# The deep stage's loop over layers, written out in line

**Profile.** The page is one execution under the profiler, slowest core; times in us unless marked ns, Lnnn a source line. Parts: engine busy times, 40 slices in busy tenths (PEclk is TensorE's granted clock), DMA queues, the critical chain, the costliest instruction groups (busy, mean ns, idle before and its releaser), DMA issues. The chain is left out here.

```text
span 4865.1 us, 172713 instructions
## 1 busy us (share of the span) xinstructions
PE 4276.7 (88%) x70208; PEld 3382.3 (70%) x70208; DVE 4016.8 (83%) x6281; ACT 3049.4 (63%) x5515; POOL 2776.0 (57%) x1392
## 2 busy tenths in 40 slices
PE   5797799999578999989999999899989999999995
PEld 4565487787557777777777777777777777777774
DVE  5334799999689998989888989989999899898983
ACT  3365333333156777777777777777777777777763
POOL 0222566666266666656666666666666666666661
PEclk9699799999789999999999999999999999999997
DMA  1233000000122324333333233332333323333232
GB/s 49 86 131 123 0 1 0 0 0 0 36 54 62 72 63 93 69 73 68 77 85 70 59 75 81 80 71 63 71 87 77 69 59 75 86 72 74 61 69 56
DMA packets 239188, 303.61 MB, mean 62 GB/s; under 512 B 93940, under 2 KB 129272, under 8 KB 237944
## 3 DMA queue, kind: packets, MB, share of 16 engines
q1 hardware_dynamic: 223192, 247.08, 22.3%
q0 software_dynamic: 15264, 46.14, 3.0%
HBM read 50.37 MB, written 28.84 MB: 16 GB/s over the span
## 5 line engine op out<-in xcount | busy, mean ns | idle before, releaser
L2094 POOL TENSOR_TENSOR raw<-raw,rs 128x1024 f32<-128x1024 f32 x384 | 792.0, 2063 | 985.3 <-DVE rs L1933 628.8
L2086 POOL TENSOR_TENSOR spare<-raw,table 128x1024 f32<-128x1024 f32 x384 | 914.3, 2391 | 261.9 <-DVE raw L1912 251.1
L1905 DVE TENSOR_TENSOR raw<-raw,table 128x1024 f32<-128x1024 f32 x384 | 772.1, 2011 | 55.0 <-POOL spare L2086 53.4
L1779 ACT ACTIVATE raw<-shared 128x512 f32<-128x512 f32 x768 | 463.3, 603 | 309.8 <-PE shared L1559 285.8
L1557 PE MATMUL shared<-wqkv_lo,xT_hi 128*128 128x512 f32 x1152 | 559.8, 486 | 38.9 <-DVE xT_lo L1942 30.1
L1899 DVE TENSOR_REDUCE ss<-spare 128x16 f32<-128x1024 f32 x384 | 466.3, 1215 | 135.2 <-ACT spare L1784 134.6
L1912 DVE TENSOR_TENSOR raw<-raw,spare 128x1024 f32<-128x1024 f32 x384 | 551.0, 1435 | 13.2
L1612 PE MATMUL trn<-ident,raw 128*128 128x128 f32 x3072 | 483.7, 280 | 15.8 <-POOL raw L2094 3.9
L1558 PE MATMUL shared<-wqkv_hi,xT_lo 128*128 128x512 f32 x1152 | 470.4, 408 | 0.0
L1559 PE MATMUL shared<-wqkv_hi,xT_hi 128*128 128x512 f32 x1152 | 469.9, 408 | 0.0
L1784 ACT ACTIVATE spare<-shared 128x512 f32<-128x512 f32 x768 | 462.2, 602 | 1.8 <-DVE ss L1899 1.8
(11 more groups left out here) (203 smaller groups left out, 9740.4 us busy)
## 6 DMA issues: line engine op xcount, KB each, us to landing
Vw<-V SPq DMA_DIRECT2D x1344, 128.0 KB
xs<-X SPq DMA_DIRECT2D x144, 128.0 KB, 2.4
Vw<-V SPq DMA_DIRECT2D x192, 64.0 KB
e_plain<-in_L_ffn_W SPq DMA_DIRECT2D x16, 704.0 KB, 4.7
split_hi<-e_high POOLq DMA_DIRECT2D x16, 704.0 KB, 5.9
split_lo<-e_low POOLq DMA_DIRECT2D x16, 704.0 KB, 7.0
wqkv_hi<-split_hi POOLq DMA_DIRECT2D x30, 256.0 KB, 3.2
wqkv_lo<-split_lo POOLq DMA_DIRECT2D x30, 256.0 KB, 3.3
```

The source lines that it names most:

```text
L1905: dve.tensor_tensor(x, x, table[:, part, 0, k][:, None, :].to_broadcast([P, H, HD]), ALU.mult).then_inc(cos_part, 1)
L2086: pool.tensor_tensor(dst, src, by[:, None].to_broadcast([P, H, 2, 32]), ALU.mult).then_inc(sin_part, 1)
L2094: pool.tensor_tensor(x, x, rs[:, at:at + H][:, :, None].to_broadcast([P, H, HD]), ALU.mult).then_inc(rotated, 1)
```

**Starting point.**

| what | value |
|---|---|
| median of 3 runs | 4855.63 us (4854.26 to 4864.38) |
| the profiled execution's own time | 4866.69 us |
| its span | 4865.1 us |
| PE busy | 4276.7 us (88%) |
| DVE busy | 4016.8 us (83%) |
| ACT busy | 3049.4 us (63%) |
| POOL busy | 2776.0 us (57%) |
| instructions | 172713 |

**Task.**

```python
x = _layernorm(x + _L0_attn_ref(...), axis=-1)
x = _layernorm(x + _L0_ffn_ref(...), axis=-1)
x = _layernorm(x + _L1_attn_ref(...), axis=-1)
x = _layernorm(x + _L1_ffn_ref(...), axis=-1)

def _L1_ffn_ref(x, Wqkv, q_scale, k_scale, Wo, ln_g, ln_b, W1, b1, W2, b2):
    for i in range(DEPTH):        # DEPTH = 6
        x = attn_layer(shift_tokens(x), Wqkv[i], q_scale[i], k_scale[i], Wo[i]) + x
        x = ffn_layer(shift_tokens(x), ln_g[i], ln_b[i], W1[i], b1[i], W2[i], b2[i]) + x
    return x
```

**Change tried.** The hardware loops over layers go, on all five engines, and SyncE's inner loops with them. The program that builds the kernel loops instead, so that all 48 pairs are laid out one behind the other, with constants where registers stood. Operations, their order on each engine, buffers and semaphores stay as they were.

```diff
 # SyncE
-            with sp.Fori(0, DEPTH - 1) as l:
-                with sp.Fori(2, GROUP - 2) as i:
-                    body(Pair(l, i))
-                body(Pair(l, GROUP - 2))
-                body(Pair(l, GROUP - 1))
-                body(Pair(l + 1, 0))
-                body(Pair(l + 1, 1))
-                load_ffn(l + 1)
-            with sp.Fori(2, GROUP - 2) as i:
-                body(Pair(DEPTH - 1, i))
-            body(Pair(DEPTH - 1, GROUP - 2))
-            body(Pair(DEPTH - 1, GROUP - 1))
+            for l in range(DEPTH):
+                for i in range(GROUP):
+                    if l > 0 or i > 1:
+                        body(Pair(l, i))
+                    if l > 0 and i == 1:
+                        load_ffn(l)
 # TensorE, and ScalarE, VectorE and GpSimd likewise
-            with pe.Fori(0, DEPTH - 1) as l:
-                for i in range(2, GROUP):
-                    body(Pair(l, i))
-                body(Pair(l + 1, 0))
-                body(Pair(l + 1, 1))
-            for i in range(2, GROUP):
-                body(Pair(DEPTH - 1, i))
+            for l in range(DEPTH):
+                for i in range(GROUP):
+                    if l > 0 or i > 1:
+                        body(Pair(l, i))
```

**Predicted.** TensorE and VectorE together were taken to bound the deep stage. 4855.6 us less 23.1 for the four jumps, nothing for registers, gave 4832.5, leaned down to 4831 us, range 4815 to 4846.

**After the run.** Change in run time: -0.46%.

The changed kernel takes 4834.13 us (median of 5, 4833.70 to 4836.86) against 4856.44 us before: ratio 0.9954, 95% interval 0.9942 to 0.9966, 22.3 us by the medians. The profiled execution of the changed kernel took 4835.1 us; that of the kernel before lay 10 us above its median, so differences between those two traces come out larger than the median's.

The account below looks back on a forecast made before the run.

Parts of the forecast that it names:

- The jump: Four pairs with the jump back take 305.05 us together, 281.96 at 70.49 each; the whole 23.1 us lies on the path.
- leaving the loop: Entering and leaving the hardware loop: left out of the 23.1 us sum, may add a few us.
- The registers: Register instructions in the loop's pairs cost nothing on the path (70.47 us with constants, 70.50 with registers); no gain booked.
- The way to the other side: Straight code fetched less smoothly: 3.51 us gap in each of 40 pairs, 140 us added, about 4973 us; slower 0.07.
- the loop's turns were read anew: Instruction queue's 8.80 MB against 172713 instructions: code is fetched either way, so longer code should not load DMA engines more.

**Why the time came out as predicted, and the reason only in part.**

**The cause.** The 22.3 us come from two engines. TensorE's jump back to the loop's start cost 11 to 14 us: the four pairs that contain it take 305.0 and 301.5 us in two traces of the kernel before, 302.0 with TensorE alone in its loop, 290.6 in the changed kernel and 290.2 with TensorE alone in line. The rest comes with VectorE's loop, in which a register instruction, 40 to 64 ns long, stands between two waits in 240 places. With VectorE alone in its loop the ratio to the kernel before is 0.9992 (0.9983 to 1.0001), with all engines in line 0.9954 (0.9942 to 0.9966). With TensorE in line already, VectorE in line too lowers the ratio from 0.9966 (0.9953 to 0.9978) to 0.9947 (0.9934 to 0.9961), 9 us by the ratios; these two intervals overlap a little, but the slowest execution with both in line took 4835.5 us and the fastest with TensorE alone 4841.1. With both in line and ScalarE, GpSimd and SyncE still looping, the kernel takes 4833.0 us; with all five in line, 4834.1. So these two engines carry the whole gain.

**The time: right.** 4831 us was predicted and 4834.1 measured, inside the range of 4815 to 4846; a gain of about 25 us was forecast, 22.3 came. That it came so close is in part luck: one step took too much and another too little, as follows.

**The jump: right in kind, too large.** The prediction compared the four pairs with a jump with an ordinary pair (70.49 us) and booked the whole surplus, 23.1 us. That step took too much: trace against trace the four pairs give back 14.4 us, and 10.9 us against a second trace of the kernel before. The first pair of a layer is long by itself, at 72.5 to 72.9 us in line, since TensorE waits there 1.22 us for GpSimd, which has just issued two loads of the feed-forward's weights (0.64 and 0.54 us), and 1.70 us for VectorE. While TensorE stood at the jump for 3.51 us, these waits ran out unseen behind it. The right comparison was a pair at the same place in a layer without a jump, and the kernel before had one: the first pair behind the loop, 72.8 us in both kernels. Against that the four surpluses add up to 13.9 us. That also shows that leaving the loop costs nothing, where the prediction allowed for a few us. Entering it may cost some: with one jump in place of four, the first pair behind the entry took 74.45 us against 72.85 in line.

**The registers: wrong.** The prediction held that register instructions cost nothing on the path that sets the end, since a pair in line took 70.47 us and one in the loop 70.50. This step failed. One pair of each kind can't tell: in line the same pair took 70.05 us in the changed kernel, the one in the loop 69.83 in the second trace of the kernel before. Nor were the two alike, with granted clocks of TensorE of 0.93 and 0.98. The register instructions cost VectorE 0.11 us ahead of each maximum's subtraction and 0.09 us in each square-root iteration, 24 us of idle time in all: 23.5 and 10.8 us ahead of these operations in the kernel before, 6.6 and 3.3 in the changed one. With the first of five turns in line and the other four in two turns of two layers, so that 32 of 40 pairs keep registers and one jump of four is left, 20.1 and 9.2 us are there: this goes by the registers and not by the jumps. With VectorE alone in its loop the idle time is back to the tenth and the kernel took 4854.6 us, although its first pairs took 72.7 us, as without a jump. The trace before held these 23.5 and 10.8 us, with next to no releaser, among VectorE's operations, though not on its page. What was over-booked on the jump and what was missed on the registers nearly cancelled.

**The way to the other side did not happen.** The prediction feared that straight code might be fetched with gaps. It isn't: in the pairs that were in the loop no idle time of TensorE without a releaser is longer than 1.74 us, and such gaps stood in the kernel before too; its instruction queue moved 8.55 MB against 8.80. That bears out the prediction's reading that the loop's turns were read anew.

**How VectorE's loss reaches the end: as TensorE's busy time.** Take the 35 pairs between the first block of the feed-forward and the loop's end that hold no jump. TensorE is idle in them for 200.7 us in both traces of the kernel before and for 201.8 in the changed one; its busy time is what falls, from 2289.7 and 2279.5 to 2268.2 us. With VectorE alone in its loop it is busy 2289.1 us, with TensorE and VectorE in line 2269.8. The sums over these 35 windows, in this order:

```profile
sum 2490.40, PE 2289.68 PEld 1817.21 DVE 2248.77 ACT 1860.87 POOL 1593.95; mean PE 65.42 PEld 51.92 DVE 64.25 ACT 53.17 POOL 45.54
sum 2480.20, PE 2279.47 PEld 1809.24 DVE 2248.82 ACT 1860.60 POOL 1596.52; mean PE 65.13 PEld 51.69 DVE 64.25 ACT 53.16 POOL 45.61
sum 2469.93, PE 2268.15 PEld 1804.52 DVE 2252.34 ACT 1860.40 POOL 1627.86; mean PE 64.80 PEld 51.56 DVE 64.35 ACT 53.15 POOL 46.51
sum 2486.93, PE 2289.06 PEld 1815.62 DVE 2249.83 ACT 1859.94 POOL 1596.21; mean PE 65.40 PEld 51.87 DVE 64.28 ACT 53.14 POOL 45.61
sum 2465.98, PE 2269.79 PEld 1804.80 DVE 2253.78 ACT 1861.15 POOL 1594.55; mean PE 64.85 PEld 51.57 DVE 64.39 ACT 53.18 POOL 45.56
```

The granted clock of TensorE, as a mean over the 35 windows, is 0.973, 0.980, 0.988, 0.974 and 0.985, in the same order. Over all the traces, TensorE is busy 2279.5 to 2289.7 us in these pairs where VectorE loops and 2268.2 to 2274.8 where it stands in line. One stretch that shows the difference: the third product of a group takes 0.39 us at the granted clock of 1.00 (2.4 GHz), as here in the changed kernel

```profile
2396.28 0.50 PE L1551 MATMUL shared<-wqkv_lo,xT_hi 128*128 128x512 f32 x1
2396.62 0.39 PE L1552 MATMUL shared<-wqkv_hi,xT_lo 128*128 128x512 f32 x1
2396.85 0.39 PE L1553 MATMUL shared<-wqkv_hi,xT_hi 128*128 128x512 f32 x1
```

and 0.63 us in the same place of the kernel before, where the granted clock over these products is 0.50 (1.2 GHz). Ahead of them TensorE had idled 1.71 and 2.12 us, against 0.95 and 1.95 in the changed kernel:

```profile
2403.03 0.80 PE L1557 MATMUL shared<-wqkv_lo,xT_hi 128*128 128x512 f32 x1
2403.62 0.63 PE L1558 MATMUL shared<-wqkv_hi,xT_lo 128*128 128x512 f32 x1
2404.05 0.63 PE L1559 MATMUL shared<-wqkv_hi,xT_hi 128*128 128x512 f32 x1
```

In those 35 pairs such slow third products, of 0.55 us or more, number 40 and 34 in the two traces of the kernel before, 42 with TensorE alone in line and 51 with VectorE alone in its loop, but 22 in the changed kernel, 26 with TensorE alone in its loop and 27 with TensorE and VectorE in line. Most of the difference stands in the feed-forward's products (12, 13, 19 and 25 against 1, 1 and 7); the one above is of the projection. So they go with VectorE's loop. By which of its late steps VectorE brings the clock down, and whether the clock accounts for all of the longer busy time, was not isolated.

**Open.** VectorE's loop costs 9 us where ScalarE, GpSimd and SyncE loop too, and 18 to 20 us where all four other engines stand in line (4854.6 against 4834.1 us; 18.5 by the ratios). TensorE's loop alone costs 13.6 us by the ratios. With all five engines looping the loss is 22.3, so the two losses hide each other in part, and no single split of the 22.3 us is right. Why VectorE's loop is dearer by itself the runs do not say. Nor was it tried whether the two waits in the other order would take the register instruction off VectorE's path.

**What to carry to other kernels.**

To price a loop's jump, compare the pair that contains it with a pair at the same place of the work that has none, not with an average one: the gap of one engine hides waits that come to light when it goes. Then look at each engine's idle time that no releaser explains; on an engine that others wait for, a register instruction between two waits adds up at a tenth of a microsecond each time, and can be worth as much as the jumps. Only the engines on the path need to be laid out in line: here two of five gave the whole gain.

**What the runs showed of the hardware that was not expected.**

A jump back over a loop body that spans eight pairs idled TensorE for 3.2 to 4.9 us at the four jumps of the kernel before (3.51 at the first); at the first jump VectorE idled 2.32 us, ScalarE 2.45 and GpSimd 1.80, and with TensorE in line their jumps cost nothing in these pairs. TensorE's compare-and-branch at the loop's end is recorded at 3.4 to 5.0 us in the four turns that jump back, and at 0.08 us in the one that doesn't (ns: shortest, median, longest):

```profile
L1752 PEldq COMPARE_BRANCH  x5: 83/3516/4997, 2075.6 to 4372.8; - x5
```

The Trainium skill, in "Advanced Engine Details and Errata", section "Control Flow Timing", gives about 108 ns for compare-and-branch. The trace comes near with 83 ns where the loop ends, and shows more than 30 times the 108 ns where it jumps back, so the branch itself isn't what is paid here. The same page's section "ISA Cache" says that an engine holds 32 KB of instructions, TensorE 128 KB, in lines of 16 KB. The trace agrees in the size of a line (8.80 MB in 537 packets are 16.4 KB each). One pair's window has 11 of these packets, so a turn of eight pairs is, by an estimate from that, 1.4 MB of TensorE's code, far more than is held.

At each of the 13 jumps in the four traces with TensorE looping, one of these packets starts 0.7 to 1.5 us into the branch and has arrived 2.1 to 3.0 us into it, before the branch ends. The longest branch, 5.0 us, has the longest packet, 2.2 us. So fetching the code at the jump's target is part of the gap; what the rest is was not shown.

A wait on two semaphores with counts from registers cost VectorE 0.09 to 0.11 us more than one with constants, on average over the 240 places where the loop had it on these two operations. In the trace a register instruction of 40 to 64 ns stands between the two waits there, and none in line. The three steps of the square-root iteration behind the subtraction, which wait on one semaphore each, lost next to nothing: 9.9 to 10.1 us of idle time over 288 operations, against 9.9 in line.
